# Four source tiles a visit: the other value made on GpSimd in SBUF instead of on TensorE and ScalarE in PSUM

## The edit

In tiles 3, 8, 14 and 25 of each visit, for the second head of the pair, the kind 1 value is made by GpSimd in SBUF: the larger of `ratio * j` and `j'` (one `tensor_scalar`), times a factor row (one `tensor_tensor`). These steps have no difference, Relu or add-back. The last visit has three of them. The two rows of a visit are broadcast from DRAM to all partitions, 512 KB each, during the visit before. Their exponentials are made, transposed and stored ahead of the layer. To have room, the sums of visits 6 to 9 use other buffers: those of 6, 7 and 8 are stored to DRAM and are loaded again during the last visit. Some semaphores are shared with the general form of the layer, which isn't run.

```diff
+DIRECT_TILES = (3, 8, 14, 25)
+DIRECT_ROWS_AT = 30
+LAST_DIRECT_ROW = 14
+KEPT = 6
+MOVED = (6, 7, 8, 9)
+STORE_AT = 24
...
+            sp.wait_ge(r0_copied, 2)
+            sp.dma_start(g.direct_dram.rearrange("m t s q i -> (t s q) m i"), direct_t[:]).then_inc(g.rows_stored, 16)
+            sp.wait_ge(g.rows_stored, 32)
...
+            nc.scalar.activation(i_direct[:, :, 0, :], yz[:, 0, :, H + 1:2 * H:2], ACT.Exp,
+                                 scale=1.0 - SLOPE1).then_inc(direct_made, 1)
+            nc.scalar.activation(i_direct[:, :, 1, :], logs[:, :, 0, 1:H:2], ACT.Exp, scale=SLOPE1).then_inc(direct_made, 1)
+            nc.scalar.activation(g.j_direct[:], logs[:, :, 1:4:2, 1:H:2], ACT.Exp)
...
+            pe.wait_ge(direct_made, 2)
+            pe.wait_ge(r0_copied, 1)
+            direct_flat = i_direct[:].rearrange("p t s q -> p (t s q)")
+            for m in range(2):
+                last = nc.tensor.transpose(ps[PB][:, (2 + m) * P:(3 + m) * P], direct_flat[:, m * P:(m + 1) * P], g.ident[:])
+            last.then_inc(r0_turned, 1)
...
+                def load_direct(v):
+
+                    q, b = visits[v]
+                    if v >= 1:
+                        sp.wait_ge(direct_done, PER_VISIT * v)
+                    for side in range(2):
+                        src = g.direct_dram[b // 2, b % 2 * IT0:(b % 2 + 1) * IT0, side, q, :].unsqueeze(0)
+                        sp.dma_start((direct_ratio, direct_factor)[side].rearrange("p (t i) -> p t i", i=P),
+                                     src.to_broadcast([P, IT0, P])).then_inc(direct_in, 16)
+
+                load_direct(0)
                 load_rows(sp, g, 1)
...
+                    if jt == DIRECT_ROWS_AT and v + 1 < len(visits):
+                        load_direct(v + 1)
+                    if jt == STORE_AT and v - 1 in MOVED[:-1]:
+                        sp.wait_ge(scaled, v)
+                        sp.dma_start(sums_at(v - 1), sums_in_layer(g, v - 1)).then_inc(sums_stored, 16)
...
+                sp.wait_ge(selected, DIRECT[-1] + 1)
+                for v in MOVED[:-1]:
+                    sp.dma_start(sums_of(v), sums_at(v)).then_inc(last_in, 16)
+                sp.wait_ge(last_in, 16 * (len(MOVED) - 1))
...
                     nc.gpsimd.tensor_scalar(t_tile[:, n % T_TILES, e, :], r0_rows[:, v % 2, e, :], NEVER,
                                             g.tau_f[:, jt, h:h + 1], ALU.min, ALU.max).then_inc(base_ready, 1)
+                    if not by_matmul(s):
+                        k = DIRECT.index(s)
+                        if k >= 1:
+                            pool.wait_ge(selected, DIRECT[k - 1] + 1)
+                        pool.wait_ge(direct_in, 32 * (v + 1))
+                        nc.gpsimd.tensor_scalar(direct_value, direct_ratio, g.j_direct[:, jt, 1, q:q + 1],
+                                                g.j_direct[:, jt, 0, q:q + 1], ALU.mult, ALU.max).then_inc(direct_begun, 1)
+                        pool.wait_ge(direct_begun, k + 1)
+                        nc.gpsimd.tensor_tensor(direct_value, direct_value, direct_factor,
+                                                ALU.mult).then_inc(direct_done, 1)
...
-                    act.wait_ge(filled, s + 1)
-                    half = slot[s % SLOTS1].rearrange("p c k -> p (c k)")
-                    nc.scalar.activation(half, half, ACT.Relu, scale=-1.0).then_inc(rectified, 1)
+                    if by_matmul(s):
+                        act.wait_ge(filled, number(s) + 1)
+                        half = slot[s % SLOTS1].rearrange("p c k -> p (c k)")
+                        nc.scalar.activation(half, half, ACT.Relu, scale=-1.0).then_inc(rectified, 1)
...
-                    dve.wait_ge(topped, s + 1)
+                    if by_matmul(s):
+                        dve.wait_ge(topped, number(s) + 1)
+                        other = slot[s % SLOTS1].rearrange("p c k -> p (c k)")
+                    else:
+                        dve.wait_ge(direct_done, DIRECT.index(s) + 1)
+                        other = direct_value
                     nc.vector.copy_predicated(t_tile[:, n % T_TILES, e, :], code_tile[:, n % CODE_TILES, :],
-                                              slot[s % SLOTS1].rearrange("p c k -> p (c k)")).then_inc(selected, 1)
+                                              other).then_inc(selected, 1)
...
-                    if s + 1 < STEPS1:
+                    if s + 1 < STEPS1 and by_matmul(s + 1):
                         differences(s + 1)
-                    if s < STEPS1:
+                    if s < STEPS1 and by_matmul(s):
                         add_back(s)
```

More of the change, by code:

```diff
@@ L114, in gat_program @@
     g.r0_dram = dram("r0_rows", (2, NT // 2, H, P), F32)
+    g.direct_dram = dram("direct_rows", (2, NT // 2, 2, QUADS, P), F32)
     g.den_dram = dram("den_rows1", (QUADS * NBM, 2, IBM), F32)
@@ L143, in gat_program @@
         g.w_f = sb("w_f", [P, NT, H], F32)
+        g.j_direct = sb("j_direct", [P, NT, 2, QUADS], F32)
         g.last_sums = g.x1_one[:, 0:IBM]
@@ L183, in gat_program @@
             general = general_buffers(g, middle)
-        g.early_sums = sb("sums_all", [P, EARLY - 1, IBM], F32)
+        g.early_sums = sb("sums_all", [P, KEPT, IBM], F32)
+        g.direct = sb("direct", [P, len(MOVED), IBM], F32)
         layer1(nc, g, general)
@@ L673, in between @@
     r0_turned, r0_copied = sem("r0_turned"), sem("r0_copied")
+    direct_made = sem("direct_made")
     pieces_cut, pieces_turned, pieces_copied = sem("pieces_cut"), sem("pieces_turned"), sem("pieces_copied")
@@ L740, in between @@
         reach = g.sb("reach", [P, 4], F32, local)
+        i_direct = g.sb("i_direct", [P, NT, 2, QUADS], F32, local)
+        direct_t = g.sb("direct_t", [P, 2, P], F32, local)
         ps_all = local.enter_context(nc.psum_tensor("mid_ps", [P, 8, BANK], F32))
@@ L1091, in _ @@
                 copy(table_part(n), table_bank(n)).then_inc(tables_by_act, 1)
+            act.wait_ge(r0_turned, 2)
+            copy(direct_t[:].rearrange("p m i -> p (m i)"), ps[PB][:, 2 * P:4 * P]).then_inc(r0_copied, 1)
             for n in range(1, PB, 2):
@@ L1210, in program @@
                 pe.wait_ge(tables_by_dve, 3)
-                pe.wait_ge(r0_copied, 1)
+                pe.wait_ge(r0_copied, 2)
                 for n, (odd, first, m) in enumerate(score_groups(wide)):
@@ L1262, in sums_of_visit @@
         return g.last_sums
-    if v < EARLY - 1:
+    if v < KEPT:
         return g.early_sums[:, v, :]
+    if v in MOVED:
+        return g.direct[:, v - KEPT, :]
     if v == EARLY - 1:
@@ L1268, in sums_of_visit, with sums_in_layer @@
     return late[:, (v - EARLY) * IBM:(v - EARLY + 1) * IBM]
+def sums_in_layer(g, v):
+    return g.direct[:, len(MOVED) - 1, :] if v in MOVED else sums_of_visit(g, v)
 def layer1(nc, g, general):
@@ L1275, in layer1 @@
     rows_loaded = [sem(f"rows_loaded{h}") for h in range(HG)]
-    factors_loaded = sem("factors_loaded")
+    factors_loaded = direct_in = sem("factors_or_direct_in")
     kind_set = sem("kind_set")
@@ L1279, in layer1 @@
     mask_ready = sem("mask_ready")
-    w_ready = sem("w_ready")
     t_ready = sem("t1_ready")
     pairs_done = sem("pairs_done")
-    weighed = sem("weighed")
+    w_ready = direct_begun = sem("w_ready_or_direct_begun")
+    weighed = direct_done = sem("weighed_or_direct_done")
     sums_stored = g.sums_stored
-    r_stored, c_stored = sem("r_stored"), sem("c_stored")
+    r_stored = den_stored = sem("r_or_den_stored")
+    c_stored = rec_stored = sem("c_or_rec_stored")
     rows, factors, t1, mask, kind = general.rows, general.factors, general.t1, general.mask, general.kind
@@ L1293, in layer1 @@
     selected, multiplied, acc_read = sem("selected"), sem("multiplied1"), sem("acc_read")
-    den_stored, den_spread, inverted = sem("den_stored"), sem("den_spread"), sem("inverted")
-    rec_stored, rec_in, scaled = sem("rec_stored"), sem("rec_in"), sem("scaled")
+    den_spread, inverted = sem("den_spread"), sem("inverted")
+    rec_in, scaled = sem("rec_in"), sem("scaled")
     whole_in, whole_scaled, whole_step = sem("whole_in"), sem("whole_scaled"), sem("whole_step")
@@ L1319, in sums_of, with by_matmul, number @@
             return sums_of_visit(g, v)
+        DIRECT = [2 * (v * NT + jt) + 1 for v in range(len(visits)) for jt in DIRECT_TILES
+                  if v < LAST or jt <= LAST_DIRECT_ROW]
+        PER_VISIT = len(DIRECT_TILES)
+        direct_ratio, direct_factor, direct_value = (g.direct[:, n, :] for n in range(3))
+        def by_matmul(s):
+            return s not in DIRECT
+        def number(s):
+            return s - sum(1 for d in DIRECT if d < s)
         def sums_at(v):
@@ L1420, in settle @@
                         sp.wait_ge(acc_read, 2 * v + 2)
-                        sp.dma_start(g.den_dram[v], sums_of(v)[F - 1:P:F, :]).then_inc(den_stored, 16)
```

(11 more changed lines are left out.)

## The program it belongs to

```python
Q = atom_embeddings @ Qw + Qb
K = atom_embeddings @ Kw + Kb
V = atom_embeddings @ Vw + Vb
S1 = jnp.einsum('id,kdh->ikh', Q, A1)
S2 = jnp.einsum('jd,kdh->jkh', K, A2)
e = S1[rows[:, None], kidx] + S2[rows[None, :], kidx]
e = jnp.where(valid, jax.nn.leaky_relu(e, negative_slope=NEG_SLOPE), 0.0)
attn = jax.nn.softmax(e, axis=1)
out = jnp.einsum('ijh,jhd->ihd', attn, Vh).reshape(n, h * d)
```

## Where the time went without the edit

| | |
|---|---|
| median of three runs | 1865.17 us (1862.88 to 1865.33) |
| profiled execution: its time, its span | 1861.9 us, 1860.1 us |
| TensorE matmul, VectorE, ScalarE, GpSimd busy | 1773.0, 1660.4, 1378.8, 1390.1 us |
| select (VectorE, `copy_predicated`) | 1024 x 1311 ns |
| kind 0's value (GpSimd, `tensor_scalar`) | 1024 x 1118 ns |
| Relu of the difference (ScalarE) | 1024 x 1008 ns |
| scaling of a visit's sums (GpSimd, `tensor_tensor`) | 2369 ns each |

### Its profile

How to read it: one execution, slowest core, us unless ns; L and a number is a source line. 1 busy time by engine, 2 the same in 40 slices (tenths; PEclk the granted TensorE clock), 3 DMA queues, 4 the chain that set the end, 5 groups by cost and what they waited for, 6 DMA issues and landing times. The chain is left out here.

```text
span 1860.1 us, 28208 instructions
## 1 busy us (share of the span) xinstructions
PE 1773.0 (95%) x10751; PEld 536.6 (29%) x10751; DVE 1660.4 (89%) x1316; ACT 1378.8 (74%) x1452; POOL 1390.1 (75%) x1209
## 2 busy tenths in 40 slices
PE   4999998589999999999999999999999999999997
PEld 2334435422222222222222222222222222222222
DVE  5999996599999999999999999999999999999995
ACT  4999994367777777777777777777777777777774
POOL 3777873377787878787888878787878787878782
PEclk8999999589999999999999999999999999999999
DMA  9999962032433121322221221222222212121111
GB/s 314 317 328 331 330 212 63 28 80 63 93 74 78 52 80 50 77 51 77 54 76 58 71 66 60 66 64 69 61 69 60 69 59 71 58 72 57 49 55 23
DMA packets 176481, 185.32 MB, mean 100 GB/s; under 512 B 24618, under 2 KB 141162, under 8 KB 175880
## 3 DMA queue, kind: packets, MB, share of 16 engines
q1 hardware_dynamic: 156664, 165.42, 30.4%
q10 hardware_dynamic: 19680, 18.10, 2.9%
HBM read 163.69 MB, written 19.78 MB: 99 GB/s over the span
## 5 line engine op out<-in xcount | busy, mean ns | idle before, releaser
L1630 DVE COPY_PREDICATED t_tile<-tables,l_ps 128x1024 f32<-128x1024 int8 x1024 | 1340.8, 1311 | 111.2 <-PE l_ps L1685 17.1
L1481 POOL TENSOR_SCALAR t_tile<-tables,tau_f 128x1024 f32<-128x1024 f32 x1024 | 1132.7, 1118 | 300.9 <-PE l_ps L1699 287.8
L1557 ACT ACTIVATE l_ps<-l_ps 128x1024 f32<-128x1024 f32 x1024 | 1032.4, 1008 | 366.4 <-PE l_ps L1675 342.7
L1699 PE MATMUL l_ps<-t_tile,front 128*64 128x512 f32 x4096 | 1105.3, 618 | 0.0
L1675 PE MATMUL l_ps<-tables 12*128 12x512 bf16 x2048 | 398.3, 386 | 11.0 <-issue 7.2
L1685 PE MATMUL l_ps<-tables 6*128 6x512 bf16 x2048 | 397.8, 385 | 4.1 <-ACT l_ps L1557 3.2
L1675 PEld LDWEIGHTS l_ps<-tables 12*128 12x128 bf16 x2048 | 96.5, 91 | 840.3 <-issue 570.1
L1699 PEld LDWEIGHTS l_ps<-t_tile,front 128*64 128x64 f32 x4096 | 202.9, 135 | 233.6 <-issue 231.8
L445 POOL TENSOR_SCALAR t<-r_bc,tau 128x1024 f32<-128x1024 f32 x128 | 197.6, 1560 | 59.8 <-PE u_ps L596 58.2
L471 DVE SCALAR_TENSOR_TENSOR t<-tp,t 128x1024 f32<-128x1024 bf16 x128 | 149.3, 1218 | 20.4 <-ACT x_one L498 19.2
L583 PE MATMUL u_ps<-t,tables 128*64 128x512 f32 x512 | 124.7, 608 | 14.7 <-DVE t L471 14.7
(11 more groups left out here) (196 smaller groups left out, 338.1 us busy)
## 6 DMA issues: line engine op xcount, KB each, us to landing
tables<-in_adj SPq DMA_DIRECT2D x32, 2048.0 KB, 10.5
tables<-codes_t SPq DMA_DIRECT2D x512, 128.0 KB, 2.3
codes_t<-x_one ACTq DMA_DIRECT2D x64, 256.0 KB, 7.3
tables<-r_rows SPq DMA_DIRECT2D x32, 512.0 KB, 10.2
front<-rec_rows SPq DMA_DIRECT2D x30, 256.0 KB, 4.0
tables<-j_rows SPq DMA_DIRECT2D x4, 288.0 KB
xT_sb<-in_xT ACTq DMA_DIRECT2D x2, 512.0 KB, 6.3
out_nodes<-o SPq DMA_DIRECT2D x4, 256.0 KB, 2.6
```

The source lines that it names most:

```text
L1481: nc.gpsimd.tensor_scalar(t_tile[:, n % T_TILES, e, :], r0_rows[:, v % 2, e, :], NEVER, g.tau_f[:, jt, h:h + 1], ALU.min, ALU.max).then_in ...
L1557: nc.scalar.activation(half, half, ACT.Relu, scale=-1.0).then_inc(rectified, 1)
L1630: nc.vector.copy_predicated(t_tile[:, n % T_TILES, e, :], code_tile[:, n % CODE_TILES, :], slot[s % SLOTS1].rearrange("p c k -> p (c k)")) ...
L1699: last = nc.tensor.matmul(acc[e * F:(e + 1) * F, c, :], xw_pair[:, q % 2, jt, e, :], t_tile[:, n % T_TILES, e, c * BANK:(c + 1) * BANK], s ...
```

## A guess before measuring

The prediction took TensorE to set the pace in the merged layer, busy 198.8 of 200 us. From 1865 us it took 31 saved, 16 returned by waits and 5 of setup: 1855 us, between 1838 and 1875.

## Timing with the edit

The edit cost 19.6% of the run time.

The changed kernel takes 2228.73 us (median of four runs, 2227.66 to 2233.88) against 1865.25 us before: a ratio of 1.1956, with a 95% interval of 1.1933 to 1.1978. That is 363 us more, where 10 us less had been forecast.

A forecast was written before the change was run, and what follows sets the result against it.

The forecast's parts named there:

- The price of the `tensor_scalar`: On GpSimd, the first of two operations added at each direct step: 1.12 us, of 3.49 us for both.
- The price of the `tensor_tensor`: On GpSimd, the second of two operations added at each direct step: 2.37 us, of 3.49 us for both.
- TensorE's gain: At 63 direct steps, dropping both small matmul pairs and the Relu saves TensorE 0.50 us each, 31 us at most.
- The wait of VectorE for GpSimd: In the merged layer, bursts of GpSimd work make VectorE wait about 1 us a visit, returning 16 of 31 us.
- The rival: Direct steps' selects read only SBUF and slow GpSimd to about 91 us a visit: 1880 us; slower overall had chance 0.27.
- Setup: Before the layer, new exponentials, transposes, the store and first broadcasts of the two rows cost about 5 us.

## Looking back

### Why the prediction was wrong

The main cause: GpSimd's two new operations for each of the 63 direct steps (the steps whose kind 1 value it makes). With both left out the kernel took 1867.38 us, against 1865 before and 2228.73 with them. Most of it is one of the two, the `tensor_scalar` with a multiply, which takes 3.78 us: with `min` in the place of `mult` it took 1.19 us and the kernel 1947.49 us, 281 of the 363 us less.

**The price of the `tensor_scalar`, taken as 1.12 us: wrong, and the largest miss.** The forecast took it from an instruction of the same shape with `min` and `max`. With five forms of the instruction by turns in the same place, they took 1.19 us (min, max), 3.70 (mult by an immediate, max), 3.70 (mult by a column, max with an immediate), 3.78 (mult and max by columns) and 2.84 us (mult alone). So a direct step cost GpSimd 3.78 + 2.35 = 6.13 us, not 3.49. By its total alone GpSimd then needs 64 x 1.12 + 4 x 6.13 + 2.37 = 98.6 us a visit, where a visit of before took 64 x 1.42 = 90.9: 16 x 7.7 = 123 us of the 363, an estimate; the rest comes of the bursts and of what follows below. The price of the `tensor_tensor`, 2.37 us, was right (2.35). The Trainium skill, "GPSIMD Engine Reference", section 3.1, gives 4497 ns for a `tensor_tensor` add of 2048 fp32 elements; half of that, as an estimate for 1024 elements, is 2.25 us, and this trace's multiply of 1024 took 2.35 us, near it.

**TensorE's gain, 0.50 us a direct step and 31 us in all: wrong, there was none.** With GpSimd's two operations left out the kernel stood at 1.0018 of before. The forecast subtracted the aggregation alone, 0.91 us, from the step, 1.42 us, as if all matmuls of a step stood in line and waited for nothing. But a difference and the preceding add-back run side by side (0.39 us each, 0.17 us apart or less), and a direct step takes away one of each of two such couples. In the trace of that run the two spacings of aggregations at a direct step were 2.81 us together, and 2.83 with nothing left out. What holds them, as the trace shows it, is a chain through ScalarE: an add-back begins 1.49 us after its own difference, when its Relu is done, then come 0.32 us to the aggregation and 1.01 us to the next difference, 2.82 us for two steps. So the busy share of TensorE, 198.8 of 200 us, hid that its pace was held by ScalarE's Relu too; this is read from the trace, and no run with a shorter Relu tests it. VectorE's direct select took 2.03 us instead of 1.31 there, and it caught up.

**The wait of VectorE for GpSimd, forecast as 1 us a visit, 16 us in all: the mechanism was right, the size was off.** It was 199.6 us, 3.2 us for each direct step. Even with the price near the forecast one (`min` for `mult`, 1.19 us) it was 56.6 us, 3.5 us a visit, of which 39 us lie in eleven waits, each at the first direct step of a visit. In ten of these GpSimd had just waited for the two broadcast rows, 46.9 us in that kernel and 40.2 us in the changed one; that the rows could come too late for an engine that runs ahead of the select was not in the sum at all.

**What a stop of TensorE costs behind it: left out.** After a stop of 2.35 us the granted clock was 0.51 for 10 us, and steps took 2.45 us instead of 1.42. The share of the span at the lower level rose from 78 to 534 us. If TensorE had set the pace in all of the added 456 us, that is 456 x (1 - 1.42 / 2.45) = 192 us, an upper estimate. With 28 small matmuls put into each stop the kernel was 42 us faster in its one run and VectorE's idle time ahead of the other selects 51.5 us less, with the waits for GpSimd near unchanged (203.6 us): that much the run supports. The rest of the 132 us by which this idle time rose is not separated: the lower clock and the time that the engines need to fill again after a stop both lie in it.

**The rival, that SBUF operands bring VectorE and GpSimd into each other's way: it exists, but it is not the cause.** The direct select took 2.12 us, 63 x 0.81 = 51 us in the changed kernel. With an immediate as the multiply's scalar it took 1.34 us and the kernel 2174 us, 54 less, with the waits for GpSimd as in the changed kernel (200.4 us); and with GpSimd's two operations left out it took 2.03 us and cost nothing. The forecast had put 1880 us on this way, by a sum that doesn't give it: GpSimd at 91 us a visit is the pace of before, so with 5 us of setup it comes to about 1870. The Trainium skill, "SBUF — State Buffer", section "SBUF: two separate sides", says that a VectorE operation with two inputs in SBUF and a GpSimd operation that reads SBUF exclude each other on a shared pair of ports, and that the one that starts second waits. The traces agree in kind: at 999.53 us a direct select took 2.14 us beside GpSimd, while a select from PSUM keeps its 1.31 us. With the immediate, a direct select that began 0.01 us behind a GpSimd operation took 1.32 us all the same. They differ in extent: the page has the loser wait for one whole instruction of the other, but with the work spread over tiles a direct select took 7.55 us and ended 1.14 us after a run of GpSimd operations of 8.75 us in all, five of them begun after it.

**What spreading would do: a second expectation that failed.** With the same 6.1 us of work put one and three tiles ahead, the kernel took 2231.40 us, where 1990 to 2060 had been expected. The reckoning was by GpSimd's total, 98.6 us a visit. GpSimd was then late for kind 0's value (144.5 us of waits), ran without gaps, and held off part of the direct selects (4.54 us in the mean, 2.14 in the median). So the loss isn't made by the burst ahead of one select alone, and in this order of the work the shared path does cost: 152 us more select time than with the value made just ahead.

**Setup, forecast at 5 us: too much, if anything.** The first select began at 378.8 us instead of 376.4, but in the other kernels with the same setup at 375.5 to 378.0, so that a cost of it is hardly to be told from the scatter.

Open: why the multiply costs GpSimd this much; why the clock fell with the stops filled, with TensorE hardly idle; and how much of the loss with `min` earlier rows would give back. As the kernel without GpSimd's two operations was not faster than before, neither a cheaper form nor earlier rows could by themselves bring the change below the time of before.

### What to carry to other kernels

Take the price of an instruction from one with the same operations, not only the same shape, dtype and engine: on GpSimd, `mult` in the place of `min` made a `tensor_scalar` of 128x1024 three times as long. Before subtracting a matmul's duration from a step, look whether it runs beside another one that stays, and what that one waits for: a busy share near 100% didn't show that the step was held by a chain through another engine. And if the engine that sets the pace loses its feed for a few microseconds, count its slower clock behind the stop too, and test the gain of a move first with the moved work left out: that one run (1867 us) would have shown that there was nothing to win here.

### What the runs showed of the hardware that was not expected

- On GpSimd a `tensor_scalar` of 128x1024 fp32 takes 1.19 us with `min, max`, 2.84 us with `mult` alone and 3.70 to 3.78 us with `mult, max`, steady within 13 ns.
- Whether a select from SBUF is lengthened beside GpSimd seems to hang on very little. With the new `tensor_scalar` 0.08 us shorter (3.70 instead of 3.78 us), the direct select took 1.34 us instead of 2.12 and the kernel 54 us less.
- A VectorE operation with both inputs in SBUF took 7.55 us in one case, ending 1.14 us after a gapless run of GpSimd operations of which five began behind it; the select from PSUM beside the same run took 1.30 us.
- With each stop filled with 28 small matmuls the granted clock still fell (0.923 in the mean, against 0.979 before and 0.880 unfilled), in one place at about 982.5 us, although TensorE had run matmuls of 12 rows for 3.19 us in the place of the stop, and no gap over 0.17 us is to be seen there.
